# Mean and variance of four layer normalisations from VectorE's aggregation instruction

## The chip, the cores and the metric

One core of a Trainium2 chip (trn2). The metric is the device time of one execution in microseconds; lower is better. The engines are TensorE (PE, matmuls and transposes), VectorE (DVE), ScalarE (ACT), GpSimd (POOL) and SyncE (SP, which issues the loads and stores).

## The reference

A transformer block on x of shape (8, 512, 128): a gated linear attention with 16 heads of 64, and a token-mixing feed-forward part, each with a layer normalisation in front and behind.

```
def _layernorm(x, axis=-1, eps=1e-05):
    m = jnp.mean(x, axis=axis, keepdims=True)
    v = jnp.var(x, axis=axis, keepdims=True)
    return (x - m) / jnp.sqrt(v + eps)

x = x + _layernorm(attn(_layernorm(x)))
x = x + _layernorm(ffn(_layernorm(x)))

# attn: q = elu(x Wq) + 1, k = elu(x Wk) + 1, g = sigmoid(x Wg + bg), v = x Wv
#       out = (q (k^T v)) / (q . sum k) * g, heads joined, times Wo
# ffn:  x_prev = x one token earlier; xr, xk = mixes of x and x_prev
#       out = sigmoid(xr W_r) * (relu(xk W_k)^2 W_v)
```

So each of the 8 items of the batch is normalised four times, along its 128 channels.

## The kernel before

The kernel is written engine by engine: each engine has its own instruction list, and semaphores order them (`need(engine, semaphore, b, per, n)` waits until the semaphore has reached `b * per + n`). An item b is 512 tokens, kept as 4 tiles of 128 tokens on the partitions by 128 channels. Items are pipelined: a pass of the loop runs, for item b, `outputs_and_k` (k projection, k^T x) and `q_and_gate` (q, gate, denominators), together with the outputs of item b-1 (`gate_z`, `gate_numerator`, output projection) and the feed-forward part of item b-2. Items 2 to 6 are a loop on the device; items 0, 1 and 7 and what follows them are written out with the same functions. After item 7 a closing stage does its norms and its feed-forward part in two halves of two tiles each (lines 1057 to 1116), with nothing left to run beside it.

A layer normalisation has three parts. `moments` (line 784, DVE) makes, for each tile and token, mean and variance: `bn_stats` (line 790) writes six values for a tile, which are count, mean and sum of squared deviations of the even channels, and the same of the odd ones. Six small steps over `[128 partitions, tiles]` (lines 792 to 802) combine the halves into mean (column 0 of `mv`) and variance plus epsilon (column 1); several of them wait for earlier ones by the semaphore `s_st`. Then POOL raises the variance to the power -0.5 (`rsqrt`, line 1123, in the closing stage line 1201). Then mean and factor are applied: for the block's input by DVE (`norm_x`, 819), for the attention's output by DVE (`norm_attn`, 894), for the two of the feed-forward part by ACT, for which DVE makes offsets (`offsets_x1`, 904, and `offsets_mix`, 933).

The four uses in `q_and_gate` on DVE: `moments_x(b+1)` ahead of the q steps, `moments_mix(b-2)` after the first q step, `moments_attn(b-1)` after the last, followed by `take_den` (856), `norm_attn`, `reciprocals` (862 to 868) and `moments_x1(b-1)`. On POOL, `residual1` (1147) adds the input to the normalised attention output, and `rest_k` (1134) and `rest_o` (1140) make low-order parts. On PE, `transpose_den` (409) stands ahead of the reciprocals, `transpose_z` (415) behind them; both stand in fixed places between the projections of the gate (278 to 280).

In the closing stage DVE takes the moments of both halves, then for each half normalises (1065) and adds the residual (1069); POOL meanwhile does both `rsqrt` and, after the first pair, the last step of item 6 (`residual2`, 1157).

Of the kernel before, what the change touches and what calls it, by code (L numbers as in the profile page):

```python
# [40 lines left out]
ALU = mybir.AluOpType  # L41

P = 128
B, T, C = 8, 512, 128
# [13 lines left out]
EPS = 1e-5  # L58
# [25 lines left out]
def sandwich(nc, x, Wq, Wk, Wv, Wg, bg, Wo, W_r, W_k, W_v, mu_r, mu_k, consts, fill, out):  # L84
    with ExitStack() as ctx:
        def sb(name, shape, dt=F32):
            return ctx.enter_context(nc.sbuf_tensor(name, shape, dt))

        def sem(name):
            return ctx.enter_context(nc.semaphore(name))  # L90
# [80 lines left out]
        power = sb("power", [P, NT])  # L171
# [28 lines left out]
        rt_ready, relu_ready, kact_ready = sem("rt_ready"), sem("relu_ready"), sem("kact_ready")  # L200
        mv_ready, mix_ready, mix_tr, st3, var3 = sem("mv_ready"), sem("mix_ready"), sem("mix_tr"), sem("st3"), sem("var3")
        rs3, nmr2_ready, nmr3_ready = sem("rs3"), sem("nmr2_ready"), sem("nmr3_ready")
        n3_ready, y_ready = sem("n3_ready"), sem("y_ready")

        last = {n: sem(f"last_{n}") for n in (
            "attn", "attn_tr", "stats", "var", "rstd", "n1", "x1", "x2n", "x2_tr", "x2t", "dx", "xr", "xk",
# [2 lines left out]
        def need(eng, s, b, per, n):  # L209

            if isinstance(b, int) and b * per + n <= 0:
                return
            eng.wait_ge(s, b * per + n)


        def tiles(h):
            return slice(NT // 2 * h, NT // 2 * (h + 1))
# [565 lines left out]
        def _(dve):  # L783
            def moments(src, stats, mv, s_st, s_var, b, n=slice(0, NT)):


                count = n.stop - n.start
                steps = count + 5
                for t in range(n.start, n.stop):
                    dve.bn_stats(stats[:, t, :], src(t)).then_inc(s_st, 1)  # L790
                need(dve, s_st, b, steps, count)
                dve.tensor_tensor(mv[:, n, 2], stats[:, n, 1], stats[:, n, 4], ALU.subtract).then_inc(s_st, 1)
                dve.tensor_tensor(mv[:, n, 3], stats[:, n, 1], stats[:, n, 4], ALU.add).then_inc(s_st, 1)
                dve.scalar_tensor_tensor(mv[:, n, 4], stats[:, n, 2], C * EPS, stats[:, n, 5],
                                         ALU.add, ALU.add).then_inc(s_st, 1)
                need(dve, s_st, b, steps, count + 1)
                dve.scalar_tensor_tensor(mv[:, n, 5], mv[:, n, 2], 0.25, mv[:, n, 2],
                                         ALU.mult, ALU.mult).then_inc(s_st, 1)
                need(dve, s_st, b, steps, count + 2)
                dve.tensor_scalar(mv[:, n, 0], mv[:, n, 3], 0.5, None, ALU.mult).then_inc(s_st, 1)  # L800
                need(dve, s_st, b, steps, count + 4)
                dve.scalar_tensor_tensor(mv[:, n, 1], mv[:, n, 4], 1.0 / C, mv[:, n, 5],  # L802
                                         ALU.mult, ALU.add).then_inc(s_var, 1)

            def moments_x(b):
                need(dve, ld_x, b, 16, 16)
                need(dve, rs0, b, 1, 0)
                need(dve, xn_ready, b, NT, 0)
                moments(lambda t: x_in[:, t, :], stats0, mv0, st0, var0, b)
# [75 lines left out]
            def moments_attn(b):  # L885
                need(dve, attn_tr, b, 1, 1)
                need(dve, n1_ready, b, NT, 0)
                moments(lambda t: sbank[:, P * t:P * t + P], stats1, mv1, st1, var1, b)
# [8 lines left out]
            def moments_x1(b):  # L897
                need(dve, x1_ready, b, 1, 1)
                need(dve, x2n_ready, b, NT, 0)
                moments(lambda t: x1[:, t, :], stats2, mv2, st2, var2, b)  # L900
# [218 lines left out]
        @block.gpsimd  # L1119
        def _(pool):  # L1120
            def rsqrt(b, var_ready, mv, rstd, s):
                need(pool, var_ready, b, 1, 1)
                pool.tensor_tensor(rstd[:, :], mv[:, :, 1], power[:, :], ALU.pow).then_inc(s, 1)  # L1123

            def split_x(b):
                need(pool, xnhi_ready, b, 1, 1)
                need(pool, k_used, b, NK, 0)
                pool.tensor_tensor(xn_lo[:, :, :], xn[:, :, :], xn_hi[:, :, :].bitcast(F32),  # L1128
                                   ALU.subtract).then_inc(xnlo_ready, 1)

            def rest_k(b, i):
                need(pool, khi_ready, b, NK, i + 1)
                need(pool, k_used, b, NK, i + 1 - RING)
                pool.tensor_tensor(k_lo[:, i % RING, :], k[:, i, :],  # L1134
                                   k_hi[:, i % RING, :].bitcast(F32), ALU.subtract).then_inc(klo_ready, 1)

            def rest_o(b, c):
                need(pool, ohi_ready, b, NC, c + 1)
                need(pool, o_used, b, NC, c + 1 - RING)
                pool.tensor_tensor(o_lo[:, c % RING, :], o[:, c, :],  # L1140
                                   o_hi[:, c % RING, :].bitcast(F32), ALU.subtract).then_inc(olo_ready, 1)

            def residual1(b):
                need(pool, n1_ready, b, NT, NT)
                need(pool, ld_res, b, 16, 16)
                need(pool, y_ready, b, 1, 0)
                pool.tensor_tensor(x1[:, :, :], n1[:, :, :], x_res[:, :, :], ALU.add).then_inc(x1_ready, 1)

            def difference(b):
                need(pool, x2t_ready, b, 1, 1)  # L1150
                need(pool, xk_ready, b, 1, 0)
                pool.tensor_tensor(dx, x2t[:, 1:T + 1], x2t[:, 0:T], ALU.subtract).then_inc(dx_ready, 1)

            def residual2(b):
                need(pool, n3_ready, b, NT, NT)
                need(pool, st_out, b, 16, 0)
                pool.tensor_tensor(y_out[:, :, :], n3[:, :, :], x1[:, :, :], ALU.add).then_inc(y_ready, 1)

            def outputs_and_k(b, main, one, two):
                for i in range(NK):  # L1160
                    if main and i == 0:
                        split_x(b)
                    if two and i == 2:
                        difference(b - 2)
                    if one:
                        rest_o(b - 1, i)
                    if main:
                        rest_k(b, i)

            def q_and_gate(b, one, two, ahead):  # L1170
                if ahead:
                    rsqrt(b + 1, var0, mv0, rstd0, rs0)
                if two:
                    rsqrt(b - 2, var3, mv3, rstd3, rs3)
                if two:
                    residual2(b - 2)
                if one:
                    rsqrt(b - 1, var1, mv1, rstd1, rs1)
                    residual1(b - 1)
                    rsqrt(b - 1, var2, mv2, rstd2, rs2)  # L1180

            pool.wait_ge(fills, 1)
            rsqrt(0, var0, mv0, rstd0, rs0)
            outputs_and_k(0, True, False, False)
            q_and_gate(0, False, False, True)
            outputs_and_k(1, True, True, False)
            q_and_gate(1, True, False, True)
            with pool.Fori(2, B - 1) as b:
                outputs_and_k(b, True, True, True)
                q_and_gate(b, True, True, True)  # L1190
            outputs_and_k(B - 1, True, True, True)
            q_and_gate(B - 1, True, True, False)
            outputs_and_k(B, False, True, True)
            rsqrt(B - 2, var3, mv3, rstd3, rs3)

            pool.wait_ge(n1_ready, (B - 1) * NT)
            pool.wait_ge(x2n_ready, (B - 1) * NT)
            for i, (mv, rstd) in enumerate(((mv1, rstd1), (mv2, rstd2), (mv3, rstd3))):
                for h in range(2):
                    pool.wait_ge(last["var"], 2 * i + h + 1)  # L1200
                    pool.tensor_tensor(rstd[:, tiles(h)], mv[:, tiles(h), 1], power[:, tiles(h)],
                                       ALU.pow).then_inc(last["rstd"], 1)
                if i == 0:
                    residual2(B - 2)
# [21 lines left out]
```

## Time and profile before

| what | value |
|---|---|
| time, median of 3 runs | 409.24 us (408.75 to 409.38) |
| the profiled execution | 410.99 us, of which span 409.2 us |
| PE busy (matmul) | 373.9 us, 91% of the span |
| DVE busy | 321.0 us, 78% |
| ACT busy | 272.1 us, 67% |
| POOL busy | 240.3 us, 59% |
| bn_stats (L790), 128 instructions | 14.3 + 7.9 + 6.1 us |
| the six small steps, four tiles, 29 times | 7.2 + 4.6 + 11.3 + 4.6 + 4.7 + 4.9 us |
| the six small steps, two tiles, 6 times | 1.0 + 0.9 + 0.9 + 0.9 + 1.0 + 1.0 us |

The span is the time from the first to the last instruction on the core; the rest of the execution lies around it. Busy times of small DVE instructions overlap, since one starts before the one ahead has ended. A time in the rows below is counted from the start of the span; a line of a timeline that stands for several equal instructions says so behind the shapes (x4).

### The profile page before, as it was taken

Reading aid. Unit: us, or ns where it says so; the run is one execution under the profiler, and the core shown is the slowest. Engines: PE = TensorE matmul, PEld = TensorE weight load, DVE = VectorE, ACT = ScalarE, POOL = GpSimd, SP = SyncE. Lnnn points to the kernel's source line nnn. Section 1 sums busy time; section 2 is a strip of 40 time slices with the busy share of each in tenths; the row PEclk is TensorE's granted clock in tenths of the full one; section 3 lists DMA queues with packets and bytes.
Section 4 is the critical chain, followed back from the end, with each engine's and each line's share of the span. In section 5 each row is a group of like instructions: output and inputs, shape, how many; then the busy total and the mean of one; then the engine's idle time right before and its main releaser. Section 6 shows DMA issues by size and latency. Waiting matters only on the chain.

```text
span 409.2 us, 6852 instructions
## 1 busy us (share of the span) xinstructions
PE 373.9 (91%) x1785; PEld 257.7 (63%) x1785; DVE 321.0 (78%) x811; ACT 272.1 (67%) x488; POOL 240.3 (59%) x196
## 2 busy tenths in 40 slices
PE   1578999999999999999999999999999999999633
PEld 0346667866676666866676666867676667755322
DVE  4589487887788886987788886987798875787684
ACT  1475876678748876678748876688648975774312
POOL 1285079427973498537972598438953698238431
PEclk9999999999999999999999999999999999999956
DMA  8960100010001000020001000020000000000000
GB/s 214 255 136 2 52 0 2 0 31 24 0 2 54 26 0 0 0 77 0 0 0 51 26 0 0 9 68 0 0 0 26 26 1 2 26 27 0 1 27 26
DMA packets 16024, 12.15 MB, mean 30 GB/s; under 512 B 1035, under 2 KB 14859, under 8 KB 16004
## 3 DMA queue, kind: packets, MB, share of 16 engines
q1 hardware_dynamic: 15714, 11.18, 10.4%
q10 hardware_dynamic: 292, 0.77, 0.8%
q8 instruction: 7, 0.11, 0.1%
q14 instruction: 11, 0.09, 0.1%
HBM read 9.85 MB, written 2.10 MB: 29 GB/s over the span
## 4 chain that ended last, share of the span: by engine, by line
PE 83%; DVE 7%; issue 3%; DMA 2%; POOL 2%; ACT 1%; SPq 0%; POOLq 0%; ACTq 0%; DVEq 0%
PE bank L278 18%; PE bank L280 17%; PE bank L279 17%; PE bank L394 13%; PE bank L385 3%; PE bank L370 3%; PE bank L284 3%; DMA gate_out<-in_L_attn_Wk_dram 2%; PE bank L335 2%; PE bank L432 1%; PE bank L437 1%; PE bank L441 1%; PE bank L547 1%; DVE tail L937 1%; PE bank L415 1%
## 5 line engine op out<-in xcount | busy, mean ns | idle before, releaser
L1134 POOL TENSOR_TENSOR k_lo<-kq,k_hi 128x512 fp32r<-128x512 f32 x64 | 92.5, 1445 | 9.9 <-ACT k_hi L594 9.9
L1140 POOL TENSOR_TENSOR o_lo<-gate_out,o_hi 128x512 fp32r<-128x512 f32 x64 | 82.5, 1289 | 20.8 <-ACT o_hi L628 20.8
L1123 POOL TENSOR_TENSOR rstd<-mv,power 128x4 f32<-128x4 f32 x29 | 29.3, 1012 | 62.2 <-DVE mv L802 62.2
L394 PE MATMUL bank<-kq,kv 128*128 128x512 f32 x128 | 65.3, 592 | 0.0
L602 ACT ACTIVATE e<-bank,minus 128x512 f32<-128x512 f32 x64 | 43.3, 692 | 30.9 <-PE bank L280 30.9
L876 DVE SCALAR_TENSOR_TENSOR gz<-gate_out,bank 128x512 f32<-128x512 f32 x64 | 43.7, 683 | 24.1 <-PE bank L385 23.5
L830 DVE SCALAR_TENSOR_TENSOR kq<-e,bank 128x512 f32<-128x512 f32 x64 | 43.8, 684 | 21.6 <-ACT e L588 21.1
L588 ACT ACTIVATE e<-bank,minus 128x512 f32<-128x512 f32 x64 | 43.0, 681 | 22.7 <-PE bank L280 22.4
L594 ACT ACTIVATE k_hi<-kq 128x512 fp32r<-128x512 f32 x64 | 40.4, 631 | 17.2 <-DVE kq L830 16.4
L628 ACT ACTIVATE o_hi<-gate_out 128x512 fp32r<-128x512 f32 x64 | 39.9, 623 | 17.5 <-DVE gate_out L882 17.4
L836 DVE SCALAR_TENSOR_TENSOR kq<-e,bank 128x512 f32<-128x512 f32 x64 | 43.0, 685 | 8.9 <-ACT e L602 7.6
L882 DVE TENSOR_TENSOR gate_out<-gz,bank 128x512 f32<-128x512 f32 x64 | 44.0, 687 | 7.5 <-PE bank L394 6.4
L608 ACT ACTIVATE gate_out<-bank 128x512 f32<-128x512 f32 x64 | 38.3, 599 | 13.8 <-PE bank L280 9.5
L278 PE MATMUL bank<-whi_k,xt_hi 128*128 128x512 f32 x64 | 42.5, 664 | 5.3 <-DVE wlo_k L1041 5.3
L385 PE MATMUL bank<-z,sel 128*128 128x512 f32 x64 | 38.1, 595 | 0.0
L394 PEld LDWEIGHTS bank<-kq,kv 128*128 128x128 f32 x128 | 24.1, 189 | 10.6 <-issue 5.3
L278 PE MATMUL bank<-xt_hi,whi_q 128*128 128x512 f32 x64 | 27.4, 428 | 1.3 <-DVE kq L830 1.3
L278 PE MATMUL bank<-o_hi,whi_o 128*128 128x512 f32 x64 | 27.3, 427 | 1.1 <-POOL o_lo L1140 1.1
L278 PE MATMUL bank<-k_hi,xn_hi 128*128 128x512 f32 x64 | 25.5, 398 | 2.8 <-ACT k_hi L594 1.4
L278 PE MATMUL bank<-xt_hi,whi_g 128*128 128x512 f32 x64 | 27.5, 430 | 0.0
L278 PEld LDWEIGHTS bank<-whi_k,xt_hi 128*128 128x128 f32 x64 | 12.6, 196 | 22.1 <-issue 16.3
L1128 POOL TENSOR_TENSOR xn_lo<-xn,xn_hi 128x512 fp32r<-128x512 f32 x8 | 10.7, 1333 | 26.8 <-ACT xn_hi L575 26.8
(135 smaller groups left out, 855.4 us busy)
## 6 DMA issues: line engine op xcount, KB each, us to landing
x_in<-in_L_attn_x_dram SPq DMA_DIRECT2D x8, 256.0 KB, 2.9
x_res<-in_L_attn_x_dram SPq DMA_DIRECT2D x8, 256.0 KB, 2.8
out_dram<-y_out SPq DMA_DIRECT2D x7, 256.0 KB, 2.4
cst<-in_consts_dram ACTq DMA_DIRECT2D x1, 656.0 KB, 10.1
gz<-in_L_attn_Wo_dram SPq DMA_DIRECT2D x1, 512.0 KB, 17.2
tail<-in_L_attn_Wk_dram SPq DMA_DIRECT2D x1, 448.0 KB, 4.8
gate_out<-in_L_attn_Wk_dram SPq DMA_DIRECT2D x1, 448.0 KB, 6.4
tail<-in_L_attn_Wq_dram SPq DMA_DIRECT2D x1, 448.0 KB, 9.3
```

The lines of the kernel that those rows point to most:

```text
L278: pe.matmul(dst, s_hi, m_hi, start=start, stop=False)
L279: pe.matmul(dst, s_hi, m_lo, start=False, stop=False)
L280: return pe.matmul(dst, s_lo, m_hi, start=False, stop=stop)
L385: pe.matmul(zbank(b, c)[:, :], sel[:, c, :], z[:, :], start=True, stop=True).then_inc(zb_ready, 1)
L394: pe.matmul(numbank(b, c)[:, :], kv[:, c, :], q[:, c, :], start=True, stop=True).then_inc(num_ready, 1)
L588: act.activation(e[:, i % RING, :], kbanks(b)[i % len(kbanks(b))][:, :], ACT.Exp, bias=minus1[:, 0:1]).then_inc(ek_ready, 1)
L602: act.activation(e[:, c % RING, :], ybank[c % YB][:, :], ACT.Exp, bias=minus1[:, 0:1]).then_inc(eq_ready, 1)
L830: dve.scalar_tensor_tensor(k[:, i, :], e[:, i % RING, :], 1.0, kbanks(b)[i % len(kbanks(b))][:, :], ALU.min, ALU.max).then_inc(k_ready, 1)
L876: dve.scalar_tensor_tensor(gz[:, c % 2, :], th[:, c, :], 1.0, zbank(b, c)[:, :], ALU.add, ALU.mult).then_inc(gz_ready, 1)
L882: dve.tensor_tensor(o[:, c, :], gz[:, c % 2, :], numbank(b, c)[:, :], ALU.mult).then_inc(o_ready, 1)
L1134: pool.tensor_tensor(k_lo[:, i % RING, :], k[:, i, :], k_hi[:, i % RING, :].bitcast(F32), ALU.subtract).then_inc(klo_ready, 1)
L1140: pool.tensor_tensor(o_lo[:, c % RING, :], o[:, c, :], o_hi[:, c % RING, :].bitcast(F32), ALU.subtract).then_inc(olo_ready, 1)
```

## The change

`moments` keeps its bn_stats. The six small steps are taken out. In their place DVE waits for the statistics with a bare semaphore increment (on a new semaphore that nobody waits for), issues one `bn_aggr` for each tile, which combines the six values into mean and variance (columns 0 and 1 of `mv`), waits for them, and adds epsilon with one `tensor_scalar` (column 2). POOL's `rsqrt` reads column 2 in place of column 1. For four tiles that is ten instructions before and nine after with the increment not counted; for two tiles eight and five.

```diff
--- before.py
+++ after.py
@@ -200,7 +200,7 @@
         rt_ready, relu_ready, kact_ready = sem("rt_ready"), sem("relu_ready"), sem("kact_ready")
         mv_ready, mix_ready, mix_tr, st3, var3 = sem("mv_ready"), sem("mix_ready"), sem("mix_tr"), sem("st3"), sem("var3")
         rs3, nmr2_ready, nmr3_ready = sem("rs3"), sem("nmr2_ready"), sem("nmr3_ready")
-        n3_ready, y_ready = sem("n3_ready"), sem("y_ready")
+        n3_ready, y_ready, stats_read = sem("n3_ready"), sem("y_ready"), sem("stats_read")
 
         last = {n: sem(f"last_{n}") for n in (
             "attn", "attn_tr", "stats", "var", "rstd", "n1", "x1", "x2n", "x2_tr", "x2t", "dx", "xr", "xk",
@@ -785,22 +785,14 @@
 
 
                 count = n.stop - n.start
-                steps = count + 5
                 for t in range(n.start, n.stop):
                     dve.bn_stats(stats[:, t, :], src(t)).then_inc(s_st, 1)
-                need(dve, s_st, b, steps, count)
-                dve.tensor_tensor(mv[:, n, 2], stats[:, n, 1], stats[:, n, 4], ALU.subtract).then_inc(s_st, 1)
-                dve.tensor_tensor(mv[:, n, 3], stats[:, n, 1], stats[:, n, 4], ALU.add).then_inc(s_st, 1)
-                dve.scalar_tensor_tensor(mv[:, n, 4], stats[:, n, 2], C * EPS, stats[:, n, 5],
-                                         ALU.add, ALU.add).then_inc(s_st, 1)
-                need(dve, s_st, b, steps, count + 1)
-                dve.scalar_tensor_tensor(mv[:, n, 5], mv[:, n, 2], 0.25, mv[:, n, 2],
-                                         ALU.mult, ALU.mult).then_inc(s_st, 1)
-                need(dve, s_st, b, steps, count + 2)
-                dve.tensor_scalar(mv[:, n, 0], mv[:, n, 3], 0.5, None, ALU.mult).then_inc(s_st, 1)
-                need(dve, s_st, b, steps, count + 4)
-                dve.scalar_tensor_tensor(mv[:, n, 1], mv[:, n, 4], 1.0 / C, mv[:, n, 5],
-                                         ALU.mult, ALU.add).then_inc(s_var, 1)
+                need(dve, s_st, b, 2 * count, count)
+                dve.sem_inc(stats_read, 1)
+                for t in range(n.start, n.stop):
+                    dve.bn_aggr(mv[:, t, 0:2], stats[:, t, :]).then_inc(s_st, 1)
+                need(dve, s_st, b, 2 * count, 2 * count)
+                dve.tensor_scalar(mv[:, n, 2], mv[:, n, 1], EPS, None, ALU.add).then_inc(s_var, 1)
 
             def moments_x(b):
                 need(dve, ld_x, b, 16, 16)
@@ -1120,7 +1112,7 @@
         def _(pool):
             def rsqrt(b, var_ready, mv, rstd, s):
                 need(pool, var_ready, b, 1, 1)
-                pool.tensor_tensor(rstd[:, :], mv[:, :, 1], power[:, :], ALU.pow).then_inc(s, 1)
+                pool.tensor_tensor(rstd[:, :], mv[:, :, 2], power[:, :], ALU.pow).then_inc(s, 1)
 
             def split_x(b):
                 need(pool, xnhi_ready, b, 1, 1)
@@ -1198,7 +1190,7 @@
             for i, (mv, rstd) in enumerate(((mv1, rstd1), (mv2, rstd2), (mv3, rstd3))):
                 for h in range(2):
                     pool.wait_ge(last["var"], 2 * i + h + 1)
-                    pool.tensor_tensor(rstd[:, tiles(h)], mv[:, tiles(h), 1], power[:, tiles(h)],
+                    pool.tensor_tensor(rstd[:, tiles(h)], mv[:, tiles(h), 2], power[:, tiles(h)],
                                        ALU.pow).then_inc(last["rstd"], 1)
                 if i == 0:
                     residual2(B - 2)
```

## Rows read from the trace of the kernel before

**Rows 1.** The page, the chain that ended last, shares of the span by engine.
```profile
PE 83%; DVE 7%; issue 3%; DMA 2%; POOL 2%; ACT 1%; SPq 0%; POOLq 0%; ACTq 0%; DVEq 0%
```

**Rows 2.** Timeline of PE, one loop pass: start us, us, engine, line, out<-in.
```profile
226.61 0.39 PE L279 MATMUL bank<-xt_lo,whi_g 128*128 128x512 f32 x1
226.84 0.40 PE L280 MATMUL bank<-xt_hi,wlo_g 128*128 128x512 f32 x1
227.23 0.66 PE L415 MATMUL bank<-cst,zt 128*128 128x128 f32 x4
```

**Rows 3.** Timeline of DVE, same pass, moments of attention to the reciprocals.
```profile
221.23 0.89 DVE L790 BATCH_NORM_STATS2 stats<-bank 128x6 f32<-128x128 f32 x4
222.15 0.17 DVE L792 TENSOR_TENSOR mv<-stats 128x4 f32<-128x4 f32 x1
222.23 0.16 DVE L793 TENSOR_TENSOR mv<-stats 128x4 f32<-128x4 f32 x1
...
222.58 0.17 DVE L802 SCALAR_TENSOR_TENSOR mv<-mv 128x4 f32<-128x4 f32 x1
...
223.88 1.36 DVE L894 TENSOR_SCALAR tail<-bank,mv,rstd 128x128 f32<-128x128 f32 x4
225.19 0.56 DVE L862 RECIPROCAL zt_f<-bank 128x64 f32<-128x64 f32 x1
225.78 1.03 DVE L865 CAST zt_hi<-zt_f 128x64 fp32r<-128x64 f32 x1
...
226.95 0.22 DVE L868 TENSOR_TENSOR zt<-zt_f,zt_hi 128x64 f32<-128x64 f32 x1
```

**Rows 4.** Timeline of DVE, item 0, where POOL is idle.
```profile
47.97 0.19 DVE L865 CAST zt_hi<-zt_f 128x64 fp32r<-128x64 f32 x1
48.20 0.20 DVE L867 COPY zt<-zt_hi 128x64 f32<-128x64 f32 x1
```

**Rows 5.** Timeline of POOL, same pass; in brackets idle time before and its releaser.
```profile
222.83 1.02 POOL L1123 TENSOR_TENSOR rstd<-mv,power 128x4 f32<-128x4 f32 x1 [3.75 <-DVE mv L802]
225.47 1.28 POOL L1147 TENSOR_TENSOR tail<-tail,x_res 128x512 f32<-128x512 f32 x1 [1.63 <-DVE tail L894]
```

**Rows 6.** Timeline of all engines, start of the last item's closing stage.
```profile
385.11 1.01 POOL L1123 TENSOR_TENSOR rstd<-mv,power 128x4 f32<-128x4 f32 x1 [0.95 <-DVE mv L802]
...
386.23 0.49 DVE L790 BATCH_NORM_STATS2 stats<-bank 128x6 f32<-128x128 f32 x2
...
387.16 0.16 DVE L802 SCALAR_TENSOR_TENSOR mv<-mv 128x2 f32<-128x2 f32 x1
387.24 0.49 DVE L790 BATCH_NORM_STATS2 stats<-bank 128x6 f32<-128x128 f32 x2
...
388.17 0.16 DVE L802 SCALAR_TENSOR_TENSOR mv<-mv 128x2 f32<-128x2 f32 x1
388.32 0.73 DVE L1065 TENSOR_SCALAR tail<-bank,mv,rstd 128x128 f32<-128x128 f32 x2
...
389.08 1.26 POOL L1157 TENSOR_TENSOR y_out<-n,tail 128x512 f32<-128x512 f32 x1
389.08 1.53 DVE L1069 TENSOR_TENSOR x_in<-tail,x_res 128x256 f32<-128x256 f32 x1
...
391.29 0.43 DVE L1069 TENSOR_TENSOR x_in<-tail,x_res 128x256 f32<-128x256 f32 x1
```

**Rows 7.** Timelines of POOL and DVE, second norm of item 6.
```profile
364.70 1.02 POOL L1123 TENSOR_TENSOR rstd<-mv,power 128x4 f32<-128x4 f32 x1 [1.90 <-DVE mv L802]
...
365.75 0.16 DVE L904 SCALAR_TENSOR_TENSOR nmr<-mv,rstd 128x4 f32<-128x4 f32 x1
```

**Rows 8.** Timelines of DVE, POOL and PE, while item 0 runs.
```profile
34.46 1.25 DVE L792 TENSOR_TENSOR mv<-stats 128x4 f32<-128x4 f32 x1
...
34.39 1.29 POOL L1134 TENSOR_TENSOR k_lo<-kq,k_hi 128x512 fp32r<-128x512 f32 x1 [0.21 <-ACT k_hi L594]
...
41.13 0.39 PE L280 MATMUL bank<-xt_hi,wlo_q 128*128 128x512 f32 x1
41.49 0.48 PE L278 MATMUL bank<-xt_hi,whi_g 128*128 128x512 f32 x1
```

## The prediction

> **What bounds the kernel now.** I read the chain that ended last first. PE holds 83% of it and DVE 7% [rows 1]: while the eight items are in flight the time is set by matmuls standing back to back, so work taken from DVE is worth something only where PE, or the chain behind the last item, waits for a normalisation. So I then looked for gaps between matmuls. In one of the equal passes of the loop, just before the transposes of z (L415), the matmul ahead issues at 226.84 and matmuls there follow each other every 0.23 us, so L415 could issue at 227.07; it starts at 227.23, 0.16 us late [rows 2]. DVE shows why: the last step of the reciprocals (L868) ends at 226.95 + 0.22 = 227.17 [rows 3].
>
> Followed back, that gap reaches the changed code. L868 is late because the cast L865 took 1.03 us, where the same cast with POOL idle takes 0.19 [rows 3, 4]; it ends when POOL's residual1 ends, 225.47 + 1.28 = 226.75 [rows 5]. Residual1 starts once L894 has normalised. L894 starts at 223.88, which is the end of POOL's rsqrt, 222.83 + 1.02 = 223.85, plus 0.03 [rows 3, 5]. And rsqrt starts 0.08 after L802, the last of the six small steps, ends at 222.58 + 0.17 = 222.75. So **moments of the attention rows are on the path**: each 0.01 us on them is 0.01 us on PE's gap. The same picture stands in items 2 to 7. In item 1 the gap is closed with about 0.03 us to spare.
>
> The other place is the last item, where nothing runs beside the chain. There each normalisation works in two halves of two tiles, both on DVE before the next step starts.
>
> **The change, part by part.** Call t0 the end of the last bn_stats.
>
> *Four tiles before.* t0 = 221.23 + 0.89 = 222.12; L792 starts 0.03 later (that is a wait for DVE's own result); L802 ends at 222.75 [rows 3]. So 0.63 us. A step that waits for nothing follows after 0.08 (L792 to L793) and lasts about 0.16: 0.085 of its duration lies past the next one's start.
>
> *Two tiles before.* 386.23 + 0.49 = 386.72 to 387.16 + 0.16 = 387.32: 0.60 us [rows 6].
>
> *After.* A wait for the statistics, carried by a bare semaphore increment, then one bn_aggr for each tile, a wait for the last of them, and one tensor_scalar. No row has a bn_aggr or a bare increment, so both are bounded.
>
> The increment: between L802 at 388.17 and L1065 at 388.32 stand two waits more than elsewhere, and the distance is 0.15 in place of 0.08 [rows 6], 0.035 for each instruction that only the queue handles. Bounds 0 (hidden) and 0.07; I take 0.04, so the first bn_aggr starts at t0 + 0.07.
>
> The bn_aggr reads 6 values and writes 2. Its distance p to the next: the small step on 4 values gives 0.08 and, rounded down, 0.075 as the lower bound. The same family at 128 values, bn_stats, takes 0.89 for four and 0.49 for two [rows 3, 6], so 0.40 / 2 = 0.20 apart and 0.29 long, the far upper bound. A division is the costly thing in an aggregate: the reciprocal L862 takes 0.56 for 64 values [rows 3], (0.56 - 0.085) / 64 = 0.0074 each, and six at that rate on top of 0.07 give 0.115. I take p = 0.09, nearer to the small step, whose size it has. Its duration is p + 0.085.
>
> The tensor_scalar is the old L800 in form, 0.165, 0.03 after the last bn_aggr has ended. That wait is the price of the new form: the old six steps overlap, the new last two don't.
>
> Sum for n tiles: 0.07 + (n - 1)p + (p + 0.085) + 0.03 + 0.165 = 0.35 + np. Four tiles: 0.71, against 0.63, **0.08 longer**. Two tiles: 0.53, against 0.60, **0.07 shorter**.
>
> *Where these count.* (1) Moments of attention, items 2 to 7: 6 x 0.08 = +0.48; item 1, after its 0.03 of slack, +0.05. (2) The second norm of item 6 (moments_x1, whose result ACT needs before it can round the last item's first heads): rsqrt ends at 364.70 + 1.02 = 365.72 and L904 starts at 365.75 [rows 7]: +0.08, on top of the shift in (1), since these moments begin behind L868. (3) Item 6's last norm: its rsqrt ends at 385.11 + 1.01 = 386.12, the offsets and then the first half's bn_stats follow it at 386.23 [rows 6]: +0.08. (4) The last item's three norms, two halves each, the first pair of which rows 6 shows: 6 x -0.07 = -0.42. (5) The moments of item 1's input, taken while item 0 runs: L792 at 34.46 is held for 1.25 us, until POOL's L1134 ends at 34.39 + 1.29 = 35.68, and from there DVE runs without a break through the q steps for which PE waits: the matmul after 41.13 could issue at 41.36 and issues at 41.49 [rows 8]. With one input from SBUF a bn_aggr need not be held, so the stretch ends about 0.3 earlier and closes this gap: -0.13 (bounds -0.13 and 0, if it is held too).
>
> *What is hidden.* The other moments of the input inside the loop, the mix norm and the second norm of items before the sixth have slack: the second norm's result is read behind a gate step for which DVE idles anyway. POOL reads column 2 of the same tile in place of column 1: 0. Nothing is moved past another queue, and no DMA is touched.
>
> Total: 0.48 + 0.05 + 0.08 + 0.08 - 0.42 - 0.13 = **+0.14 us**. The sum stands against the profiled execution (span 409.2, 410.99 with what lies around it); that execution is 1.75 above the median of 409.24, and I put the difference on the median: 409.4. With p from 0.075 to 0.115 the total runs from -0.57 to +1.34, and the increment's 0 to 0.07 adds -0.6 to +0.45, since some fifteen stretches contain it.
>
> **Rivals.** *Aggregation is dearer than I take it, and PE's gap grows (slower).* From p = 0.104 on, 9 x 0.136 - 0.03 - 6 x 0.042 - 0.13 = +0.81, so the kernel is measurably slower; at 0.115 it is 410.6, and at the price of bn_stats (0.20 apart, 0.29 long) four tiles are 0.07 + 0.60 + 0.29 + 0.03 + 0.165 - 0.63 = 0.52 longer and two, with one distance, 0.15: 9 x 0.52 + 6 x 0.15 - 0.13 - 0.03 = +5.4, 414.6. For it: two results with a division in them. Against: six values are few. 27%, most of it near 410.6.
>
> *The end of the last item reshuffles, or the new steps are as cheap as the smallest (faster).* L1069 takes 1.53 where its twin takes 0.43, because POOL's residual L1157 starts at the same 389.08 [rows 6]. If DVE comes first, L1069 ends at 389.51, POOL runs to 390.8 and the twin ends at 391.2 in place of 391.72: -0.5. Against it: both hang on the end of the same moments, so both move alike. With p = 0.075 as well, 409.24 - 0.57 - 0.5 = 408.2. 8%.
>
> *The number of instructions decides, and waits cost nothing (faster).* Then four tiles lose one step of 0.08 (6 to 5) and two tiles lose three (6 to 3): 7 x -0.08 - 6 x 0.24 - 0.13 = -2.1, 407.1 (item 1 and the second norm gain nothing, being held elsewhere). Against it, the cast at 47.97 lasts 0.19 and the step that needs it comes at 48.20 [rows 4]: 0.23, where a step that needs nothing comes after about 0.1. 5%. The Trainium skill says this in "VectorE: DVE Perf Modes", section "Rules for kernel authors": minimise the count of operations, not of semaphores. By that rule 407.1 would be the forecast; the trace speaks against it for such short steps.
>
> **How the numbers follow.** 0.2% of 409.24, 0.8 us, is about what a measurement of this kernel can tell from no change. My own case, 408.5 to 410.0 with 409.4 likeliest, has 60%. Slower has 27% from the first rival and 2% from the edge of my own, 29%. Faster has 8% and 5%, 13%. Same gets the rest, 58%. The range takes in the bounds of p and of the increment, down to 408.3 and up to 411.0; it leaves out bn_stats' price and the count rule.
>
> **What would show it.** In the changed trace the distance from t0 to the end of the tensor_scalar should be 0.71 for four tiles and 0.53 for two, with bn_aggr 0.09 apart. L415 should start about 0.24 late in place of 0.16 and the loop's pass should grow by the same 0.08. The last item, from L790 at 386.23 to the end, should be about 0.4 shorter. Held steps of 1.2 us before the input's rsqrt should shrink to the one tensor_scalar. The forecast is wrong if bn_aggr stand more than 0.1 apart, if L415 starts on time (the gap then hung on something else), or if L1069 is no longer held.

## The result, and the profile after

The changed kernel took 411.48 us (median of 8 runs, 410.50 to 412.69) where the kernel before took 409.61 beside it (8 runs, 408.75 to 410.50): a ratio of 1.0044, 95% interval 1.0026 to 1.0061, so +1.8 us with 1.1 to 2.5. The forecast was 409.4, no difference that can be measured; the time lies above the range, which ended at 411.0. Two later measurements of the same kernel, each against its own runs of the kernel before, gave less: 1.0017 (1.0008 to 1.0026) and 1.0016 (1.0002 to 1.0029), some +0.7 us. Slower it is in all three, by an amount that they don't agree on; that is taken up at the end. The profiled execution of after took 411.3 with a span of 409.5, that of before 410.99 with 409.2.

VectorE (DVE) does less work in it than before. From the page of after (busy us, share of the span, instructions):

```profile
PE 373.6 (91%) x1785; PEld 257.7 (63%) x1785; DVE 315.9 (77%) x764; ACT 272.1 (66%) x488; POOL 240.2 (59%) x196
...
PE 67%; DVE 12%; issue 10%; POOL 5%; ACT 4%; DMA 2%; SPq 0%; POOLq 0%; ACTq 0%; DVEq 0%
```

The page of before had 321.0 us in 811 instructions for DVE: 47 instructions and 5.1 us of work are gone, and the kernel is slower. The second line is the chain that ended last, by engine, and it answers to [rows 1]: PE's share falls from 83% to 67%, what DVE, POOL and the issue of instructions hold grows. So the place to look is where PE waits for DVE. The same pass as in [rows 3], from the timeline of DVE (start, duration, line, out<-in; in brackets the idle time before and its releaser; the lines have moved up by 8 or less: bn_stats is L789, the cast L857, the last step of the reciprocals L860):

```profile
221.19 0.88 DVE L789 BATCH_NORM_STATS2 stats<-bank 128x6 f32<-128x128 f32 x4
222.23 0.38 DVE L793 BATCH_NORM_AGGREGATE mv<-stats 128x2 f32<-128x6 f32 x4 [0.15 <-DVE stats L789]
222.64 0.17 DVE L795 TENSOR_SCALAR mv<-mv 128x4 f32<-128x4 f32 x1
...
223.95 1.37 DVE L886 TENSOR_SCALAR tail<-bank,mv,rstd 128x128 f32<-128x128 f32 x4
225.24 0.55 DVE L854 RECIPROCAL zt_f<-bank 128x64 f32<-128x64 f32 x1
225.82 1.06 DVE L857 CAST zt_hi<-zt_f 128x64 fp32r<-128x64 f32 x1
226.91 0.20 DVE L859 COPY zt<-zt_hi 128x64 f32<-128x64 f32 x1
227.02 0.22 DVE L860 TENSOR_TENSOR zt<-zt_f,zt_hi 128x64 f32<-128x64 f32 x1
```

t0 is 221.19 + 0.88 = 222.07, the tensor_scalar ends at 222.81: **0.74 us** where the six small steps took 0.63. The row to look at is the second, for its bracket: the first aggregation starts 0.15 us behind the statistics, where the first small step of before stood 0.03 behind them [rows 3]. From there POOL and PE follow as they did (timelines of POOL and of PE):

```profile
222.90 1.02 POOL L1115 TENSOR_TENSOR rstd<-mv,power 128x4 f32<-128x4 f32 x1 [3.86 <-DVE mv L795]
225.55 1.28 POOL L1139 TENSOR_TENSOR tail<-tail,x_res 128x512 f32<-128x512 f32 x1 [1.63 <-DVE tail L886]
```
```profile
226.58 0.39 PE L279 MATMUL bank<-xt_lo,whi_g 128*128 128x512 f32 x1
226.81 0.40 PE L280 MATMUL bank<-xt_hi,wlo_g 128*128 128x512 f32 x1
227.30 0.66 PE L415 MATMUL bank<-cst,zt 128*128 128x128 f32 x4
```

rsqrt ends at 223.92 and the normalisation starts at 223.95; residual1 ends at 226.83 and the cast it holds at 226.88; L860 ends at 227.24. L415 could issue at 226.81 + 0.23 = 227.04 and issues at 227.30: 0.26 late, where [rows 2] gave 0.16. In what follows "L415's gap" is this number, worked out in the same way in every item:

| L415's gap, us | item 1 | items 2 to 6 | item 7 | from item 0's L415 to item 7's |
|---|---|---|---|---|
| before | 0.00 | 0.15 to 0.17 | 0.01 | 314.00 |
| after, first trace | 0.10 | 0.26 to 0.28 | 0.13 | 314.90 |
| after, second trace | 0.10 | 0.27 to 0.28 | 0.11 | 314.75 |
| after, third trace | 0.10 | 0.26 to 0.27 | 0.13 | 314.83 |

All seven gaps have grown by 0.09 to 0.13, and the stretch between the first and the last L415 by 0.75 to 0.90.

The closing stage, from the timelines of DVE and POOL (answering to [rows 6]):

```profile
386.90 0.49 DVE L789 BATCH_NORM_STATS2 stats<-bank 128x6 f32<-128x128 f32 x2
387.55 0.25 DVE L793 BATCH_NORM_AGGREGATE mv<-stats 128x2 f32<-128x6 f32 x2 [0.15 <-DVE stats L789]
387.83 0.17 DVE L795 TENSOR_SCALAR mv<-mv 128x2 f32<-128x2 f32 x1
387.91 0.49 DVE L789 BATCH_NORM_STATS2 stats<-bank 128x6 f32<-128x128 f32 x2
388.54 0.25 DVE L793 BATCH_NORM_AGGREGATE mv<-stats 128x2 f32<-128x6 f32 x2
388.82 0.17 DVE L795 TENSOR_SCALAR mv<-mv 128x2 f32<-128x2 f32 x1
389.00 0.73 DVE L1057 TENSOR_SCALAR tail<-bank,mv,rstd 128x128 f32<-128x128 f32 x2
389.77 1.51 DVE L1061 TENSOR_TENSOR x_in<-tail,x_res 128x256 f32<-128x256 f32 x1
```
```profile
389.74 1.26 POOL L1149 TENSOR_TENSOR y_out<-n,tail 128x512 f32<-128x512 f32 x1
```

For two tiles t0 is 387.39 and the end 388.00: 0.61, against 0.60 before. Both halves together, from the first bn_stats to the end of the last small step, take 2.09 in place of 2.10. The gain of 0.07 for each half is not there. L1061 (L1069 of before) is still held for 1.5 us by POOL's residual.

### The profile page after: what moved, and what is told of

It is laid out like the page before. It is cut to its first block, busy times and chain, and to the rows that moved or that the text cites. A ratio compares the mean times of both kernels' runs of the same rounds, so it can differ in the third digit from the quotient of the medians.

```text
span 409.5 us, 6800 instructions
## 1 busy us (share of the span) xinstructions
PE 373.6 (91%) x1785; PEld 257.7 (63%) x1785; DVE 315.9 (77%) x764; ACT 272.1 (66%) x488; POOL 240.2 (59%) x196
## 4 chain that ended last, share of the span: by engine, by line
PE 67%; DVE 12%; issue 10%; POOL 5%; ACT 4%; DMA 2%; SPq 0%; POOLq 0%; ACTq 0%; DVEq 0%
PE bank L278 13%; PE bank L280 13%; PE bank L279 13%; PE bank L394 13%; PE bank L385 3%; PE bank L284 2%; DMA gate_out<-in_L_attn_Wk_dram 2%; POOL rstd L1115 2%; POOL y_out L1149 2%; DVE tail L886 2%; ACT n L663 2%; PE bank L441 1%; PE bank L432 1%; PE bank L437 1%; DVE zt_hi L857 1%
## 5 line engine op out<-in xcount | busy, mean ns | idle before, releaser
L279 PE MATMUL bank<-wlo_k,xt_hi 128*128 128x512 f32 x64 | 26.1, 407 | 0.0
```

The source lines that it names most:

```text
L279: pe.matmul(dst, s_hi, m_lo, start=False, stop=False)
```

## Experiments

**The theory** after this comparison: the bare semaphore increment that carries the wait for the statistics costs 0.12 us in each stretch (0.15 less the 0.03 of an ordinary release), and only where a normalisation is waited for, above all in the moments of attention, does it reach PE. **The rivals**: that the moments of attention are not the place (the other normalisations, the closing stage or item 0 are); that the aggregation, not the increment, is dear; and that the increment costs only behind a wait against a register, as in the loop.

**1. Which normalisation?** In the first kernel the moments of attention (`st1`) keep the old six steps and the others aggregate; in the second it is the other way round.

```diff
 # attn_old                          # attn_new
+if s_st is st1:                     +if s_st is not st1:
+    ...the six steps of before...   +    ...the six steps of before...
+    return                          +    return
```

> The new form everywhere but in the moments of the attention rows, which keep the six small steps. Theory 1 (those moments sit on the chain norm_attn, residual1, cast, z transposes, and PE's gap ahead of L415 takes their length): the gap goes back from 0.26 to 0.16 us, a loop pass from 45.54 to 45.42, and the time is that of before within 0.3 us, some 0.8 below the changed kernel. Theory 2 (the loss is not tied to a place: code, queue load or the clock of the closing stage): gap and pass may go back, but the time stays near the changed kernel's, 1 us and more above before.

> The reverse: only the moments of the attention rows are in the new form (8 of 35 stretches, two of them halves). Theory 1: gap at L415 0.26, pass 45.54, time +0.8 us against before. Theory 2: a loss that goes by the number of changed stretches, about a quarter of the whole, +0.4.

With the old steps there the ratio was 0.9998 (0.9986 to 1.0010), L415's gaps 0.14 to 0.16 and its stretch 313.92. With the new form there alone it was 1.0035 (1.0022 to 1.0049), gaps 0.27 to 0.28, stretch 314.76. All the other places of the change together cost nothing that shows, this one makes the kernel slower: the theory's place holds. (The expectation counts 8 stretches with two halves among them; it is 7 of four tiles, items 0 to 6, since the closing stage has a semaphore of its own and keeps the old steps in attn_new.) Its size is more than the theory's. The kernel was run again:

> Only the attention moments in the new form, a second time. If only the stretch lengths count, +0.8 us (0.4 to 1.2); if something adds to it, +1.4 as before.

1.0036 (1.0021 to 1.0052), so +1.5 us, with the stretch at 314.74. The gaps explain 0.75 of that. In both traces of this kernel item 0 is longer too: from the statistics of item 1's input to item 0's L415 16.31 and 16.37, where the traces of before and closing_new have 15.68 to 15.70. It is not the gap that lengthens item 0, and the memset kernel below shows the same 16.32 in one trace and 15.50 in another: the granted clock of TensorE does it, as the end of the next part shows.

**2. What does an increment cost, and where?** Nine increments in place of one, first in the moments of attention, then in those of the input (items 1 to 7) and of the mix (items 0 to 5), which inside the loop the prediction called hidden.

```diff
-dve.sem_inc(stats_read, 1)
+for _ in range(9 if s_st is st1 else 1):        # inc9_attn; inc9_hidden: st0, items 1 to 7, and st3, items 0 to 5
+    dve.sem_inc(stats_read, 1)
```

> The changed kernel with nine bare increments in place of one in the attention moments of items 0 to 6. Theory 1: each costs between 0.035 (the distance found from the two extra waits ahead of L1065) and 0.12 us (if the whole late start of the first bn_aggr is the increment's): the stretch grows by 0.28 to 0.96, the gap at L415 from 0.26 by the same amount in items 1 to 7, the time by 2.0 to 6.7 us over the changed kernel. Theory 2: no growth of the gap with it, under 1 us.

> The same eight extra increments in the moments of the input (items 1 to 7) and of the mix (items 0 to 5), in 13 stretches in place of 7. Theory 1: these have slack, so gap 0.26, pass 45.54 and the time of the changed kernel within 0.3 us, though each stretch is longer by as much as in the run before. Theory 2: the time grows at least as much as there.

The first took 416.86, 1.0166 (1.0150 to 1.0182). From its timeline of DVE:

```profile
223.47 0.88 DVE L789 BATCH_NORM_STATS2 stats<-bank 128x6 f32<-128x128 f32 x4
225.25 0.38 DVE L794 BATCH_NORM_AGGREGATE mv<-stats 128x2 f32<-128x6 f32 x4 [0.90 <-DVE stats L789]
```

Eight more increments make 0.90 out of 0.15: 0.094 us each. L415's gap grows with it, to 1.0, and the stretch between the L415s by 5.3 over after, which is seven times 0.75. What is put on these moments arrives at PE in full. The second took 1.0047 (1.0031 to 1.0062), where I had expected gap and time of the changed kernel. Its gap is 0.45 to 0.47 in items 2 to 6, its stretch between the L415s 315.67, that is 0.77 over after: each pass grows by 0.17 though DVE carries 2 x 0.75 = 1.5 us more in it. So in the loop these two normalisations hide nine tenths of what is laid on them, not all; a single increment of 0.12 in each is 0.24, about a sixth of that load. Item 0 is longer as well, 15.90 from the statistics of item 1's input to its L415 against 15.51 in after: that input is the place of the prediction's term (5) and hides less.

**3. Away with the increment.** The bn_aggr can carry the wait itself where it is against a constant; so DVE's loop is written out, once with the old steps, once with the new ones and no increment. A third kernel keeps the loop, and the increment in it alone.

```diff
-with dve.Fori(2, B - 1) as b:
+for b in range(2, B - 1):            # unroll_before (old steps), unroll_no_inc
...
-dve.sem_inc(stats_read, 1)           # unroll_no_inc
+if not isinstance(b, int):           # inc_loop_only
+    dve.sem_inc(stats_read, 1)
```

> The kernel before with DVE's loop over items 2 to 6 written out, so that DVE's waits are against constants; the same instructions otherwise. A control for the next run. Theory 1: gap at L415 0.16, pass 45.42, time of before within 0.3 us. If the longer instruction list costs something, the next run's gain is to be counted from this one.

> The changed kernel with DVE's loop written out and no bare increment: the first bn_aggr carries the wait itself. Theory 1 (the increment's 0.12 us is what makes the new form longer): stretch from the end of the statistics to the end of the tensor_scalar 0.61 us for four tiles and 0.48 for two, gap at L415 0.15, closing stage 0.7 us shorter than before, time 1.1 us below before and 2 to 2.6 below the changed kernel. Rival (bn_aggr itself, or the wait for it, is what costs): stretch stays at 0.7 and more, time stays above before.

> The changed kernel, the increment left out wherever DVE's wait is against a constant: items 0, 1 and 7's part of the list and the closing stage, while the loop keeps it. Theory 1: gap at L415 0.27 inside the loop, 0 in item 1 and 0.01 in item 7; the closing stage's six halves 0.12 shorter each; together 1.2 us below the changed kernel, 0.6 above before (0.3 to 0.9). Rival as above: within 0.3 us of the changed kernel.

Writing the loop out does nothing by itself: 0.9999 (0.9986 to 1.0011). Without the increment the new form took 408.74 against 410.33, **0.9954** (0.9936 to 0.9972), and on repetition

> DVE's loop written out and no increment, a second time beside the others. The stretches put it 0.2 (item 1's input), 0.7 (closing stage) and 0.1 below before, 1.0 together; the first measurement read 1.9 (1.1 to 2.6).

409.54 against 410.75, 0.9974 (0.9962 to 0.9985). Its timeline of DVE, moments of attention and then the first half of the closing stage:

```profile
220.25 0.88 DVE L789 BATCH_NORM_STATS2 stats<-bank 128x6 f32<-128x128 f32 x4
221.16 0.38 DVE L792 BATCH_NORM_AGGREGATE mv<-stats 128x2 f32<-128x6 f32 x4
221.58 0.17 DVE L794 TENSOR_SCALAR mv<-mv 128x4 f32<-128x4 f32 x1
...
385.13 0.49 DVE L789 BATCH_NORM_STATS2 stats<-bank 128x6 f32<-128x128 f32 x2
385.66 0.25 DVE L792 BATCH_NORM_AGGREGATE mv<-stats 128x2 f32<-128x6 f32 x2
385.94 0.17 DVE L794 TENSOR_SCALAR mv<-mv 128x2 f32<-128x2 f32 x1
```

The aggregation starts 0.03 behind the statistics, as an ordinary step does. Four tiles take 221.75 - 221.13 = 0.62, two 386.11 - 385.62 = 0.49. So the aggregation is not dear: it is as quick as the six steps for four tiles and 0.11 quicker for two. The kernel with the increment in the loop alone gave 0.9990 (0.9978 to 1.0003), with gaps of 0.25 to 0.27 in items 2 to 6 and none in items 1 and 7. There the two forms stand in one trace. The time missed the expected +0.6, which had been counted from the first measurement of the change; the stretches of its trace give -0.4. The rival of the register wait falls with the closing stage of after, where all waits are against constants and the bracket is 0.15 as well.

**4. Is the held cast the link?** Residual1 is made to wait until the reciprocals are done, so that it can't stand beside the cast.

```diff
+need(pool, zt_ready, b + 1, 2, 2)    # res_late, at the head of residual1
```

> The changed kernel with one wait more: POOL's residual1 starts only when the reciprocals' last step (zt) is done. It tests the link by which the moments reach PE: if the cast is late because residual1 holds it, the cast takes 0.2 us in place of 1.06, L415 starts on time (gap 0.0 in place of 0.27) and a pass is up to 0.27 shorter, unless the second norm, which then starts 0.7 later, makes PE wait elsewhere (it has some 0.3 to spare); time between 1.6 below and 0.5 above the changed kernel. If the cast is slow for another reason, its 1.06 stays and the gap stays.

```profile
232.20 0.20 DVE L857 CAST zt_hi<-zt_f 128x64 fp32r<-128x64 f32 x1
...
234.31 0.87 DVE L789 BATCH_NORM_STATS2 stats<-tail 128x6 f32<-128x128 f32 x4 [1.55 <-POOL tail L1140]
...
237.06 1.22 DVE L896 SCALAR_TENSOR_TENSOR nmr<-mv,rstd 128x4 f32<-128x4 f32 x1
238.19 0.68 DVE L816 TENSOR_TENSOR xt_lo<-bank,xt_hi 128x512 fp32r<-128x512 f32 x1
```
```profile
239.11 0.49 PE L278 MATMUL bank<-whi_k,xt_hi 128*128 128x512 f32 x1 [1.77 <-DVE xt_lo L816]
```

The cast takes 0.20 in place of 1.06 and L415's gap is 0.0 to 0.01: the link is shown. The kernel is slower all the same, 1.0285 (1.0262 to 1.0308), some 12 us where I had expected at most 0.5 above the changed kernel. The second norm waits 1.55 for the late residual; its offsets (L896) then fall beside another step of POOL and are held for 1.22; and PE stands 1.77 for xt_lo in each pass. The order with the held cast is the better of the two.

**5. The closing stage, and another carrier.** The new form in the closing halves alone, with the increment and without it (the waits there are against constants, and the loop, with the old steps, stays a loop); and the change whole, with a memset of one element in the increment's place.

```diff
+if s_st is not last["stats"]:        # closing_new, closing_no_inc
+    ...the six steps of before...
+    return
...
-dve.sem_inc(stats_read, 1)           # closing_no_inc, memset_carrier
+dve.memset(scratch[:, :], 0.0)       # memset_carrier
```

> The new form, with its increment, in the closing stage's six halves only; all stretches of four tiles keep the old steps. Theory 1: a half's stretch is 0.61 us against 0.60, so the time is that of before within 0.3 us. Theory 2 (the closing stage holds the part of the loss that the traces don't): +0.5 to +1 us against before.

> As the run before, without the increment (the waits there are against constants). Theory 1: a half's stretch is 0.48 us, six of them behind each other on the chain, so 0.7 us below before. Theory 2: closer to before than 0.3 us.

> The changed kernel, the wait carried by a memset of one element to a spare tile in place of the bare increment. The memsets of one element at the start of the trace last 0.06 us and wait in the engine's own queue. Theory 1: first bn_aggr 0.03 + 0.06 behind the statistics in place of 0.15, gap at L415 0.21, time 0.9 below the changed kernel. If any instruction ahead of the first bn_aggr costs the same as the increment: gap 0.26 and the changed kernel's time.

> The memset in place of the increment, a second time, beside unroll_no_inc. Its stretches are as long (0.62 and 0.49 us), so the two should be equal within 0.4 us and some 0.9 below before.

The closing halves alone gave 0.9998 (0.9989 to 1.0007): nothing, as 0.61 against 0.60 says. Without the increment they gave 0.9988 (0.9975 to 1.0000), some -0.5 us of the -0.7 expected, with an interval that reaches 0. The memset gave 0.9984 (0.9973 to 0.9994), and 0.9971 (0.9958 to 0.9983) in the second measurement, 409.53 against 410.75. Its timeline of DVE:

```profile
221.04 0.88 DVE L790 BATCH_NORM_STATS2 stats<-bank 128x6 f32<-128x128 f32 x4
221.97 0.18 DVE L794 BATCH_NORM_AGGREGATE mv<-stats 128x2 f32<-128x6 f32 x1
221.99 0.06 DVE L792 MEMSET scratch<- 128x1 f32 x1
222.06 0.28 DVE L794 BATCH_NORM_AGGREGATE mv<-stats 128x2 f32<-128x6 f32 x3
222.37 0.17 DVE L796 TENSOR_SCALAR mv<-mv 128x4 f32<-128x4 f32 x1
```

The memset stands ahead of the first aggregation in the program; the trace lists it 0.02 behind, both after the statistics. 222.54 - 221.92 = 0.62 for four tiles, as with no carrier at all. I had expected L415's gap to stand a few hundredths higher than before, at 0.21; it was 0.14 to 0.16. This is a version that beats both kernels, with the loop kept as it was, one line exchanged and a spare tile of one element declared.

**6. The size once more.** The changed kernel itself, unaltered:

> The changed kernel once more, beside the others of this call. The two traces put +0.9 us between item 0's and item 7's L415 and some +0.2 behind it, less 0.2 gained at item 1's input; the times said +1.8 (1.1 to 2.5). Theory 1 alone (only stretch lengths count): +0.9, 0.5 to 1.3, and between the two L415 again 314.9. Theory 2 (something in the closing stage adds to it): +1.8 again, and from item 7's L415 to the end 46 us and more.

> The changed kernel a third time. If only the stretch lengths count, +0.9 us against before (0.5 to 1.3), as in the second measurement; if something adds to it, +1.8 as in the first.

410.92 against 410.17, and 411.18 against 410.75: the ratios that stand at the head of this part.

## Why the prediction was wrong

**The chain was right.** Moments of attention, rsqrt, the normalisation, residual1, the held cast, the last step of the reciprocals, L415: each link moved as told, and nine increments (5.3 us) and the late residual (gap 0.0) show two of them directly. The Trainium skill, in "SBUF — State Buffer", section "Who interferes with whom", states the lock behind the held cast: a cast or a tensor_scalar of DVE can run in a mode that takes a pair of ports shared with GpSimd, and then the one of the two that comes second waits until the other has ended; an instruction with one SBUF input in no such mode doesn't wait. The trace agrees with both halves. The cast takes 0.20 alone and 1.06 beside residual1; and in the moments of item 1's input, in the timelines of DVE and POOL, the four aggregations take their usual 0.38 inside POOL's step while the tensor_scalar behind them is held until that step ends at 35.43:

```profile
34.33 0.38 DVE L793 BATCH_NORM_AGGREGATE mv<-stats 128x2 f32<-128x6 f32 x4
34.75 0.71 DVE L795 TENSOR_SCALAR mv<-mv 128x4 f32<-128x4 f32 x1
```
```profile
34.15 1.28 POOL L1126 TENSOR_TENSOR k_lo<-kq,k_hi 128x512 fp32r<-128x512 f32 x1 [0.20 <-ACT k_hi L594]
```

**The step that failed is the price of the increment.** I read 0.035 for each instruction that only the queue handles from the distance of L802 to L1065 [rows 6], bounded it by 0.07 and took 0.04. It costs 0.12, and each further one 0.094. The row I took it from shows two waits behind steps already done; a wait that is truly pending, with an increment behind it, was not in the trace of before, and my upper bound came from the wrong kind of row. That bound is why the sum missed the loss; it is not the whole of why the time left the range. With every term as measured (the table below) the sum is +0.85 us, 410.1 on the median, which still lies inside. What lies between 410.1 and 411.48 is no term of the sum; the last paragraphs of this part tell what is known of it. The lower end of the range did not follow from its own terms either: -0.57 and -0.6 on 409.24 give 408.1 and not 408.3.

**p was priced too high, on the safe side.** (0.38 - 0.158) / 3 = 0.074 between two aggregations of 0.158 each; I took 0.09 and 0.175. Four tiles: 0.71 told, 0.74 measured, because the two errors nearly cancel over four distances. Two tiles: 0.53 told, 0.61 measured, because over two distances they don't. So the last item's -0.42 fell out of the sum, and that is most of what turned +0.14 into a loss.

The terms, with measured values in the prediction's places:

| term | told | read in the traces |
|---|---|---|
| (1) L415, items 2 to 7 | 6 x 0.08 = +0.48 | 6 x 0.12 = +0.72 |
| (1) L415, item 1 | +0.05 | +0.10 |
| (2) second norm of item 6 | +0.08 | +0.11 |
| (3) item 6's last norm | +0.08 | +0.09 |
| (4) six halves | 6 x -0.07 = -0.42 | 6 x 0.00 to +0.01 |
| (5) item 1's input | -0.13 | -0.19 |
| sum | +0.14 | about +0.85 |

Term (1) was wrong in a detail: item 7's gap was 0.01 before, not 0.16 as in the others, and grew by 0.12 alike. Term (2): item 6's offsets start at 366.33 where they started at 365.75 [rows 7], 0.58 later, of which 0.47 is the shift of item 7's L415 (363.27 to 363.74). Term (3): the closing stage's first bn_stats stands at 386.90 against 386.23, 0.67 later and so 0.09 more. Term (5) came by the mechanism told and went 0.06 beyond its bound: the held step of 1.25 at 34.46 [rows 8] is a tensor_scalar of 0.71 now, the matmuls around 41.4 stand 0.23 apart, and item 0 is 0.19 shorter. The bound counted one distance only; the next one, 0.31 in before (41.49 to 41.80 in the timeline of PE), closes to 0.23 as well.

**The slower rival came true in its place, by another price.** Its condition was p above 0.104 and p is 0.074; what made the stretch longer was the start. **The faster rival** by the reshuffle of L1069 did not happen (held for 1.51 and 1.53), for the reason given: both steps moved alike. **The count of instructions** did not decide. By the Trainium skill, "VectorE: DVE Perf Modes", section "Rules for kernel authors" (minimise the number of operations, not that of semaphores), 47 instructions fewer should have been a gain. The trace disagrees, because an instruction that isn't among those 47, the increment, stands in the path. With it gone the count is half right: six steps to five is worth 0.01 for four tiles and six to three 0.11 for two, where that rival of the prediction had 0.08 and 0.24.

**How the sizes add up over the runs.** Against the sum by the gaps and stretches of each trace: attn_old about 0.0 by its trace and -0.1 measured; closing_new 0.0 and -0.1; closing_no_inc -0.8 (halves -0.7) and -0.5; inc_loop_only -0.4 (stretch between the L415s +0.5, start -0.2, halves -0.7) and -0.4; the memset -0.9 and -0.7 or -1.2; unroll_no_inc -1.2 and -1.9 or -1.1. The measurements are uncertain by 0.4 to 0.8 us, so these agree.

**The granted clock of TensorE moves single executions by as much as the change does.** The pages of the profile give it in 40 slices of the span, in tenths of full speed. Here are the rows of memset_carrier, of memset_carrier_2 (the same kernel), of after and of after_again (the same kernel):

```profile
PEclk9998999999999999999999999999999999999966
PEclk9999999999999999999999999999999999999958
PEclk9999999999999999999999999999999999999956
PEclk9999999999999999999999999999999999999958
```

In the first row the fourth slice is an 8: from 32 to 34 us the granted clock was 0.50 (the 1.2 GHz level), in the second trace 1.00 (2.4 GHz). PE had been busy for 1.46 of the 3 us from 28 to 31 in both. Item 0's stretch took 16.32 in the first and 15.50 in the second. Of all the traces only this one and the two of attn_new have that dip, and they are the ones with the longer item 0; so it isn't the change that made it longer. The last slices differ too. PE stands idle in the closing stage (0.00 us busy from 388 to 392), its clock falls to 0.50, and it comes back at different times: from 398 to 402 it was 0.50 in after and 0.84 in after_again. From item 7's L415 to the last computing instruction these took 43.52 and 42.76; attn_new, whose closing stage has the same steps as that of before, took 42.59 where before took 43.64.

The times show it as well. Of the 33 runs of before in the third measurement, the ten with a mean granted clock of 0.982 or more have a median of 410.16, the 23 with 0.977 to 0.981 one of 410.92. Among runs of 0.977 to 0.981 alone the change costs 0.7 us in the second measurement (10 runs against 24) and 0.3 in the third (9 against 23); attn_new costs 1.1 and 0.7, and unroll_no_inc gains 1.4 both times (3 and 8 runs), where all runs gave 1.9 and 1.1.

**What stays open.** The first measurement of the change gave +1.8, its trace accounts for about 0.9, and the two later measurements gave 0.7. Both sides lie apart from the later ones: before, at 409.61, is 0.6 to 1.1 below its medians in the other four (410.17, 410.19, 410.33, 410.75), and after, at 411.48, is 0.3 to 0.6 above its repeats (410.92, 411.18), with three of its eight runs at a mean clock of 0.975. The clocks of the eight runs of before are not on record, so how much of the other microsecond the clock made is not shown. Nor is it shown why the clock falls in item 0 in some executions. Not tried: a bn_aggr that carries a wait against a register in the loop itself, with no carrier, and the addition of epsilon on POOL.

## What to carry to other kernels

Price a wait by what stands behind it: here the same wait cost 0.03 us on a computing instruction and 0.15 with a bare increment as its carrier, which is more than the step that the change saved. When a short chain of dependent steps feeds a chain that ends at PE, count the path from the last input to the last output and not the instructions; the busy time of DVE fell by 5.1 us and the kernel became slower. And when a change loses by its carrier, change the carrier before giving up the change: with a memset of one element the same idea is 0.2 to 0.3% faster than the kernel before.

## What the runs showed of the hardware

- A bare semaphore increment on DVE, behind a wait for DVE's own result, put off the next computing instruction by 0.12 us; each further one by 0.094 (0.15 with one, 0.90 with nine). A memset of one element in its place cost about 0.02.
- bn_aggr of 6 values to 2 on 128 partitions lasts 0.158 and follows the one ahead after 0.074, from this group of the trace of after (busy us, mean ns of one):

```profile
L793 DVE BATCH_NORM_AGGREGATE mv<-stats 128x2 f32<-128x6 f32 x128 | 12.5, 158 | 5.2 <-DVE stats L789 3.7
```

- Four of them took their usual 0.38 wholly inside a POOL step (34.15 to 35.43) that held the tensor_scalar of 128x4 behind them for 0.71 us. Beside another POOL step a cast of 128x64 was held for 1.06 in place of 0.20.
- A fall of the granted clock to the 1.2 GHz level for some 3 us in one execution, where PE has no slack, cost 2 us: in res_late it was 0.88, 0.50 and 0.77 in the three stretches of 2 us from 190 on, and that pass took 49.15 us where the others of the loop took 47.15 to 47.20.
